# Masking nine of 32 key tiles by matmul instead of by multiplication in a two-layer graph attention kernel

**Profiler page.** The page is one execution under the profiler, slowest core; times in us unless marked ns, Lnnn a source line. Parts: engine busy times, 40 slices in busy tenths (PEclk is TensorE's granted clock), DMA queues, the critical chain, the costliest instruction groups (busy, mean ns, idle before and its releaser), DMA issues.

```text
span 3175.0 us, 49528 instructions
## 1 busy us (share of the span) xinstructions
PE 2821.5 (89%) x16576; PEld 1007.8 (32%) x16576; DVE 2329.6 (73%) x2377; ACT 1502.1 (47%) x1440; POOL 1997.1 (63%) x818
## 2 busy tenths in 40 slices
PE   7879999998998888988898898898889889888887
PEld 3435555554443222222222222222222222222222
DVE  7873333333444799888888888878888888888886
ACT  3442222222222555565555555555555655555553
POOL 0200000001222899989989979988998998998896
PEclk9989999998999999999999999999999999999998
DMA  7235555541001000100100100010010010001000
GB/s 202 83 105 189 191 191 199 199 144 70 30 37 67 4 4 17 41 11 11 32 24 4 41 24 4 17 39 13 5 37 24 4 41 24 4 17 38 14 1 20
DMA packets 95141, 176.53 MB, mean 56 GB/s; under 512 B 27728, under 2 KB 44112, under 8 KB 93904
## 3 DMA queue, kind: packets, MB, share of 16 engines
q1 hardware_dynamic: 94928, 173.83, 16.3%
HBM read 127.14 MB, written 46.66 MB: 55 GB/s over the span
## 4 chain that ended last, share of the span: by engine, by line
PE 41%; issue 37%; POOL 12%; DVE 6%; ACT 3%; DMA 1%; POOLq 1%; SPq 0%; DVEq 0%; ACTq 0%
PE score L1096 14%; POOL work L482 11%; PE bank L1205 7%; PE score L1153 5%; PE score L1188 5%; DVE work L1004 3%; PE score L1141 3%; PE score L1195 3%; ACT score L644 2%; PE bank L1077 1%; PE score L1077 1%; PE score L1062 1%; POOL work L478 1%; DVE nodes L800 1%; POOLq L475 1%
## 5 line engine op out<-in xcount | busy, mean ns | idle before, releaser
L482 POOL TENSOR_TENSOR work<-work 128x1024 f32<-128x1024 f32 x704 | 1836.2, 2608 | 135.1 <-DVE work L1004 82.9
L644 ACT ACTIVATE score<-score,small 128x1024 f32<-128x1024 f32 x1024 | 1181.1, 1175 | 875.6 <-PE score L1188 871.0
L1004 DVE TENSOR_TENSOR work<-score,wide 128x1024 f32<-128x1024 f32 x1024 | 1217.5, 1215 | 253.0 <-POOL work L482 120.9
L1205 PE MATMUL bank<-work,nodes 128*64 128x512 f32 x4096 | 1023.0, 615 | 23.2 <-DVE work L1004 23.1
L1188 PE MATMUL score<-wide 64*128 64x512 f16 x6144 | 799.9, 381 | 243.4 <-DVE work L1004 240.0
L464 POOL TENSOR_TENSOR wide<-wide 128x512 bf16 (+1 forms) x64 | 66.4, 1039 | 782.0 <-issue 588.3
L1188 PEld LDWEIGHTS score<-wide 64*128 64x128 f16 x6144 | 239.9, 94 | 975.2 <-issue 406.5
L1096 PE MATMUL score<-wide,work 128*128 128x512 f16 x2048 | 490.4, 380 | 22.9 <-issue 15.4
L1205 PEld LDWEIGHTS bank<-work,nodes 128*64 128x64 f32 x4096 | 240.7, 137 | 561.5 <-issue 334.3
L957 DVE TENSOR_TENSOR work<-work 128x1024 f32<-128x1024 f32 x192 | 385.5, 2008 | 6.6
L731 DVE TENSOR_SCALAR work<-work 128x1024 bf16<-128x1024 f32 x128 | 88.1, 693 | 285.5 <-DMA work<-in_adj_dram 198.0
(11 more groups left out here) (105 smaller groups left out, 1395.3 us busy)
## 6 DMA issues: line engine op xcount, KB each, us to landing
work<-in_adj_dram SPq DMA_DIRECT2D x128, 512.0 KB, 6.1
adjt_dram<-work SPq DMA_DIRECT2D x32, 512.0 KB, 2.7
wide<-adjt_dram SPq DMA_DIRECT2D x32, 512.0 KB, 4.5
nodes<-in_x_dram SPq DMA_DIRECT2D x8, 1024.0 KB, 13.5
work<-in_x_dram SPq DMA_DIRECT2D x32, 256.0 KB, 2.7
x_dram<-nodes SPq DMA_DIRECT2D x32, 256.0 KB, 2.0
q_dram<-wide SPq DMA_DIRECT2D x32, 256.0 KB, 2.0
wide<-q_dram SPq DMA_DIRECT2D x32, 256.0 KB, 2.6
```

Of the source, the lines that this page charges most:

```text
L482: nc.gpsimd.tensor_tensor(pool_sum, pool_sum, prob[:, k % PB, :, :], ALU.add).then_inc(pool_added, 1)
L644: nc.scalar.activation(sc, sc, ACT.Exp, bias=neg_shift, scale=alpha).then_inc(s_exp, 1)
L1004: nc.vector.tensor_tensor(prob[:, k % PB, :, :].rearrange("p h (t n) -> p h t n", t=TB), score[at % SB][:, :, :].rearrange("p h (t n) -> p ...
L1205: last = nc.tensor.matmul(bank[6][e * HD:(e + 1) * HD, :], nodes[:, kt, (2 * r + e) * HD:(2 * r + e + 1) * HD], prob[:, k % PB, e, :], sta ...
```

**Starting point.**

- Median of three runs (lowest, highest): 3171.56 us (3170.04, 3174.8)
- Profiled execution: its time, its span: 3176.75 us, 3175.0 us
- Busy, share of the span: TensorE / VectorE / ScalarE / GpSimd: 89% / 73% / 47% / 63%
- Attention stage, 1900 to 2200 us: busy us of 300, TensorE / VectorE / ScalarE / GpSimd: 261.93 / 262.43 / 171.72 / 269.72
- Granted TensorE clock in that stretch: 0.99
- Chain of waits over the span: TensorE 41%, issue 37%, GpSimd 12%, VectorE 6%, ScalarE 3%

**Computes.**

```python
def _L1_gnn_ref(node_matrix, adjacency_matrix, Wks, Wqs, Wvs, Wo):
    adj = jnp.maximum(adjacency_matrix, jnp.eye(n))
    keys = jnp.einsum('nj,hjk->hnk', node_matrix, Wks)
    queries = jnp.einsum('nj,hjk->hnk', node_matrix, Wqs)
    values = jnp.einsum('nj,hjk->hnk', node_matrix, Wvs)
    atts = jnp.einsum('hqk,hmk->hqm', queries, keys) / key_dim ** 0.5
    atts = atts - 1e+16 * (1.0 - adj)[None, :, :]
    atts = jax.nn.softmax(atts, axis=-1)
    return jnp.einsum('hqm,hmk,hko->qo', atts, values, Wo)
```

**Change tried.** Nine tiles per pair, all at odd places, now form `OWN`. For these TensorE adds to the finished scores the product of a diagonal matrix holding -2^120 with the mask bytes read as fp8 (`block_out`, four matmuls of 128 rows by 64 columns); the bytes are flipped beforehand, once per query block, by VectorE, so that a missing edge is 2.0 and an edge 0. ScalarE takes the exponential twice, into one of two own buffers for the value product and in place in PSUM. VectorE sums the PSUM copy into `own_sum` with a factor of 64; it no longer writes a masked copy of these tiles. The same factor of 64 goes to the value rows of these tiles when the values are made. The other 23 tiles go as before, through the four buffers and GpSimd. The output projections are placed two after step 20 and two after step 27.

```diff
-OWN = (4, 5, 11, 15, 19, 23, 27, 31)
+OWN = (5, 9, 11, 15, 19, 21, 25, 29, 31)
+BLOCKED = -2.0 ** 120
...
-        after = {20: 0, 23: 1, 26: 2, 29: 3}
+        FLIP = (0, 2, 9, 17)
+        after = {20: (0, 1), 27: (2, 3)}
...
@@ scalar, exps @@
+                    if k % NT in OWN:
+                        place = own_place(k)
+                        used = own_tile(place - OB)
+                        if place >= OB or not first:
+                            act.wait_ge(pv_done, PB + STEPS * qb + used + 1)
+                        nc.scalar.activation(own_prob[place % OB], sc, ACT.Exp, bias=neg_shift, scale=alpha).then_inc(own_exp, 1)
                     nc.scalar.activation(sc, sc, ACT.Exp, bias=neg_shift, scale=alpha).then_inc(s_exp, 1)
...
@@ vector @@
+            def flip(qb, c):
+                dve.wait_ge(mask_in[c], 16 * (qb + 1))
+                for kt in OWN:
+                    if kt // KC == c:
+                        words = mask_words[:, :, kt, :]
+                        nc.vector.tensor_scalar(words, words, -1.0, 257.0 * EDGE_BYTE, ALU.mult, ALU.add).then_inc(flipped, 1)
...
+            def add_own(qb, k, sc):
+                pair = PAIRS * qb + k // NT
+                if k % NT == OWN[0]:
                     dve.wait_ge(den_done, pair + 1)
-                    nc.vector.tensor_tensor(own_sum, prob[:, (r * NT + OWN[0]) % PB, :, :], prob[:, k % PB, :, :],
-                                            ALU.add).then_inc(own_added, 1)
+                    nc.vector.tensor_scalar(own_sum, sc, float(EDGE_BYTE), None, ALU.mult).then_inc(p_masked, 1)
                 else:
-                    dve.wait_ge(own_added, OWN_ADDS * (pair + 1) + n - 1)
-                    nc.vector.tensor_tensor(own_sum, own_sum, prob[:, k % PB, :, :], ALU.add).then_inc(own_added, 1)
+                    dve.wait_ge(p_masked, STEPS * (qb + 1) + own_tile(own_place(k) - 1) + 1)
+                    nc.vector.scalar_tensor_tensor(out=own_sum, in0=sc, scalar=float(EDGE_BYTE), in1=own_sum,
+                                                   op0=ALU.mult, op1=ALU.add).then_inc(p_masked, 1)
...
@@ tensor @@
+            def block_out(qb, k, buf):
+                r, kt = k // NT, k % NT
+                if r == 0:
+                    pe.wait_ge(flipped, len(OWN) * qb + OWN.index(kt) + 1)
+                    settled(pe)
+                for e in range(2):
+                    for f in range(2):
+                        cols = slice(f * HD, (f + 1) * HD)
+                        last = nc.tensor.matmul(score[buf][cols, e, :], blocker[:, cols], mask_float[:, :, kt, :], start=False, stop=True)
                 last.then_inc(s_ready, 1)
...
@@ tensor, values @@
-                pe.wait_ge(p_masked, STEPS * (qb + 1) + k + 1)
+                if kt in OWN:
+                    place = own_place(k)
+                    pe.wait_ge(own_exp, len(OWN) * PAIRS * qb + place + 1)
+                    p = own_prob[place % OB]
+                else:
+                    pe.wait_ge(p_masked, STEPS * (qb + 1) + k + 1)
+                    p = prob[:, shared_place(k) % PB, :, :]
...
@@ tensor, attention @@
                     for a in range(at, at + TOGETHER):
                         slot_free(qb, first, a)
                         place(qb, first, a)
+                    if ring[at + 1][0] == "scores" and ring[at + 1][1] % NT in OWN:
+                        block_out(qb, ring[at + 1][1], (at + 1) % SB)
                     for a in range(at - TOGETHER, at):
                         gather(qb, first, a)
```

More of the change, by code:

```diff
@@ L63 @@
 PB = 4
-OWN = (4, 5, 11, 15, 19, 23, 27, 31)
+OB = 2
+OWN = (5, 9, 11, 15, 19, 21, 25, 29, 31)
 SHARED = [k for k in range(N // P) if k not in OWN]
+BLOCKED = -2.0 ** 120
 KB = 1024
@@ L129, in graph_layers @@
         mask = part(wide, 64 * KB, 16 * KB, U8).rearrange("p (t k n) -> p t k n", t=TB, k=NT)
-        qs = [part(wide, at * KB, 2 * KB, FP16).rearrange("p (s n) -> p s n", s=2) for at in (92, 94, 84, 86)]
+        qs = [part(wide, at * KB, 2 * KB, FP16).rearrange("p (s n) -> p s n", s=2) for at in (92, 94, 80, 82)]
+        own_prob = [part(wide, at * KB, 4 * KB, F32).rearrange("p (h n) -> p h n", h=2) for at in (84, 88)]
         prob = part(work, 0, PB * 4 * KB, F32).rearrange("p (b h n) -> p b h n", b=PB, h=2)
+        mask_float = part(wide, 64 * KB, 16 * KB, FP8).rearrange("p (t k n) -> p t k n", t=TB, k=NT)
+        mask_words = part(wide, 64 * KB, 16 * KB, mybir.dt.uint16).rearrange("p (t k n) -> p t k n", t=TB, k=NT)
         pool_sum = part(work, 16 * KB, 4 * KB, F32).rearrange("p (h n) -> p h n", h=2)
@@ L143, in graph_layers @@
         loops = sb("loops", [P, P], U8)
+        blocker = part(work, 44 * KB, 256, BF16)
+        vscale = part(work, 44 * KB + 256, 128, F32)
         diag = sb("diag", [P, 2, P], U8)
@@ L190, in graph_layers @@
         c_cast, c_tr, c_adjt, c_mm, c_acc = (sem(n) for n in ("c_cast", "c_tr", "c_adjt", "c_mm", "c_acc"))
+        blocker_ready, flipped, own_exp = sem("blocker_ready"), sem("flipped"), sem("own_exp")
         loops_ready, diag_made, diag_out = sem("loops_ready"), sem("diag_made"), [sem(f"diag_out{u}") for u in range(2)]
@@ L207, in graph_layers @@
         divided, ot_high = sem("divided"), sem("ot_high")
-        pool_added, own_added, sums_joined = sem("pool_added"), sem("own_added"), sem("sums_joined")
+        pool_added, sums_joined = sem("pool_added"), sem("sums_joined")
         o_copied, rden_done, ot_done, wo_done, out_ready = (sem(n) for n in ("o_copied", "rden_done", "ot_done", "wo_done", "out_ready"))
@@ L211, in graph_layers, with shared_place, own_place, shared_tile @@
         out_stored = [sem(f"out_stored{b}") for b in range(2)]
-        CONSTS = 8
+        CONSTS = 8 + len(OWN)
         PRODUCTS = [(a, b, c) for c in range(FC) for a, b in ((0, 0), (0, 1), (1, 0))]
         STEPS = PAIRS * NT
-        POOL_ADDS, OWN_ADDS = len(SHARED) - 1, len(OWN) - 1
-        def added(kt):
-            return max((OWN if kt in OWN else SHARED).index(kt), 1)
+        POOL_ADDS = len(SHARED) - 1
+        def shared_place(k):
+            return k // NT * len(SHARED) + SHARED.index(k % NT)
+        def own_place(k):
+            return k // NT * len(OWN) + OWN.index(k % NT)
+        def shared_tile(place):
+            return place // len(SHARED) * NT + SHARED[place % len(SHARED)]
+        def own_tile(place):
+            return place // len(OWN) * NT + OWN[place % len(OWN)]
+        assert len(SHARED) * PAIRS % PB == 0 and len(OWN) * PAIRS % OB == 0 and all(k % 2 for k in OWN)
+        FLIP = (0, 2, 9, 17)
         JOIN, SUM_UP, INVERT, DIVIDE, HIGH, LOW = 1, 3, (6, 8, 10, 13), 14, 16, 17
-        after = {20: 0, 23: 1, 26: 2, 29: 3}
+        after = {20: (0, 1), 27: (2, 3)}
         ring = []
@@ L232, in graph_layers @@
             ring.append(("scores", k))
-            if k in after:
-                ring.append(("output", after[k]))
+            for r in after.get(k, ()):
+                ring.append(("output", r))
         TOGETHER = 2
-        assert len(ring) % SB == 0 and len(ring) % TOGETHER == 0 and len(after) == TB
+        assert len(ring) % SB == 0 and len(ring) % TOGETHER == 0
         def projected(g, idx, s):
@@ L439, in _ @@
             nc.gpsimd.memset(esplit[:, :, 2, :], 0.0).then_inc(e_zero, 1)
-            pool.wait_ge(zeroed, 2)
+            nc.gpsimd.memset(vscale[:, :], 1.0).then_inc(zeroed, 1)
+            pool.wait_ge(zeroed, 3)
+            for kt in OWN:
+                nc.gpsimd.memset(vscale[:, kt:kt + 1], float(EDGE_BYTE)).then_inc(consts_ready, 1)
             for m in (identf, identb):
@@ L477, in _ @@
                             pool.wait_ge(sums_joined, pair + 1)
-                            nc.gpsimd.tensor_tensor(pool_sum, prob[:, (r * NT + SHARED[0]) % PB, :, :], prob[:, k % PB, :, :],
-                                                    ALU.add).then_inc(pool_added, 1)
+                            nc.gpsimd.tensor_tensor(pool_sum, prob[:, (shared_place(k) - 1) % PB, :, :],
+                                                    prob[:, shared_place(k) % PB, :, :], ALU.add).then_inc(pool_added, 1)
                         else:
                             pool.wait_ge(pool_added, POOL_ADDS * (pair + 1) + n - 1)
-                            nc.gpsimd.tensor_tensor(pool_sum, pool_sum, prob[:, k % PB, :, :], ALU.add).then_inc(pool_added, 1)
+                            nc.gpsimd.tensor_tensor(pool_sum, pool_sum, prob[:, shared_place(k) % PB, :, :], ALU.add).then_inc(pool_added, 1)
         @block.scalar
@@ L607, in project @@
                     settled(act)
-                    nc.scalar.copy(nodes[:, bass.ds(t, 1), :].rearrange("p o d -> p (o d)"), bank[2 + j % 2]).then_inc(d_vout, 1)
+                    nc.scalar.activation(nodes[:, bass.ds(t, 1), :].rearrange("p o d -> p (o d)"), bank[2 + j % 2], ACT.Copy,
+                                         scale=vscale[:, bass.ds(t, 1)]).then_inc(d_vout, 1)
                 for idx in range(8):
```

(44 more changed lines are left out.)

**Predicted.** The prediction took TensorE (61 us a pair) and GpSimd (57.4 us plus about 2 us) as limits after the change; with 2.5 us of stalls a pair takes 63.5 us, 32 x 3.6 = 115 us less: 3055 us, range 3005 to 3120 us.

**After the run.** Faster: a run takes 4.8% less time than it did.

The changed kernel takes 3018.6 us (3017.46 to 3018.99, four runs), against 3170.8 us (3167.37 to 3174.8) for the kernel before: ratio 0.9519, 95% interval 0.9502 to 0.9535.

What follows compares the result with a forecast made beforehand.

Steps and rivals of the forecast that it cites:

- the flips: On VectorE, flipping the mask bytes was to cost well under 1 us a pair.
- TensorE becomes the limit: Attention stage after the change: TensorE at 61 us a pair and GpSimd at 57.4 us plus about 2 us become the limits.
- TensorE's bare pace: Attention steps on TensorE: left alone, two steps take 3.27 us, so its own need is 52.3 us for 16 such repeats.
- The rival: Attention, TensorE: added matmuls not abreast, about 0.9 us a tile, and 1.90 us a step true need: 3230 us; slower 0.09.
- TensorE's need: Attention stage, per pair: 56.4 us before the change plus 4.5 us for the masking matmuls, 61 us in all.
- stalls: Attention stage, per pair: some 2.5 us of standing still left after the change, making a pair 63.5 us.
- GpSimd's addition: GpSimd's sums in the attention stage: 23 additions of 2.61 us per pair, 60 us.
- GpSimd's new need: GpSimd's sums after the change: 22 additions remain per pair, 57.4 us, plus about 2 us for the join.
- TensorE's waits: Attention stage before the change: TensorE stands still for 191 us, waiting for masked tiles to free score slots.
- one addition less on GpSimd: GpSimd's sums per pair: the change takes one of 23 additions away, leaving 57.4 us.
- buffers that reach further: Attention stage: the four buffers reach further because only 23 of 32 tiles use them; no separate size given.

**Why the prediction was right in its direction and range, and too small.**

**Main cause.** In the kernel before, VectorE's additions of two SBUF tiles and GpSimd's additions shut each other out: a VectorE addition of 1.22 us took 2.0 us in the mean and up to 3.4 us, a GpSimd addition of 2.36 us took up to 3.5 us. GpSimd's stream, lengthened by this, set the pace in the plain pairs, those without output products: of 63.8 us between two joins of the sums (where VectorE adds GpSimd's sum to its own, once a pair) it stood still for 1.3 us. The change sums the own tiles from PSUM, and both stand at their bare lengths, 1.22 and 2.36 us. Putting only this into the kernel before (sums of unmasked exponentials from PSUM) gave 3003 us, 166 us less than before; taking only this out of the changed kernel (sums from SBUF again) gave 3178 us, as slow as before. Masking by TensorE is what makes it possible, since the sum from PSUM must find masked exponentials there; it is a cost and not the gain: without its four matmuls per tile the changed kernel took 2981 us, 37 us less, and without the flips of the mask bytes 2984 us, 34 us less.

**Right: TensorE becomes the limit.** The prediction took TensorE's bare pace, 3.27 us for two steps, and not its recorded busy time of 1.90 us a step, as its need. In plain pairs after the change the chain of waits holds TensorE alone, and the second pair of a block takes 56.5 us: 16 x 3.27 us + 9 x 0.40 us for the masking + about 1.1 us for the denominators = 57.0 us. The rival, that recorded busy time is true need and the new matmuls do not run abreast (3230 us), is wrong on both points: four matmuls of 64 columns added 0.40 us and not 0.9 us; and with the masking matmuls left out the second pair of a block took 52.9 us, 55.7 us with a quarter of a block's output products, where 1.90 us a step, which has these products in it, would make 60.8 us.

**Mis-sized, the term that made the forecast too small: TensorE's need.** The prediction put 61 us of TensorE work and 2.5 us of stalls on a pair, 63.5 us; measured over whole blocks it is 61.7 us (246.7 / 4). The stalls were about right in the mean but not in place: plain pairs have next to none (56.5 to 57.3 us), and the first pair of a block takes 76.1 us where 56.5 us and four output products of 2.8 us make 67.7 us, which is 8.4 us a block or 2.1 us a pair. The need was too high: 56.5 + 11.2 / 4 = 59.3 us and not 61, more than half of it because the masking takes 0.40 us a tile and not 0.5 us (0.9 us a pair). It foretold 3.6 us less per pair; 152 / 32 = 4.75 us came.

**Mis-read: GpSimd's addition.** 2.61 us was taken as its price, and 57.4 us as GpSimd's new need. The price was 2.36 us; the rest was waiting for VectorE, which the profile counts inside the instruction. Its need after is 51.9 us. This did not spoil the sum, because TensorE needs more. But the prediction did not see what held the kernel before: by its count the engines needed 52, 56 and 60 us where a pair took 67 us, and it put the gain down to TensorE's waits, one addition less on GpSimd and buffers that reach further. The time fell into the range because TensorE's need after the change, which holds the changed kernel, was nearly right; the reason for the gain was not foreseen, and to that extent the agreement is luck.

Short additions on GpSimd alone would not have been enough. With the sums from PSUM and VectorE's time filled up again by reciprocals that go nowhere, GpSimd's additions were all short and the kernel took 3130 us, only 40 us less than before; GpSimd then stood still for 5.8 us between two joins of plain pairs, mostly waiting for VectorE. So VectorE stood close behind GpSimd, and the change shortens both. How far the two losses add or hide each other is not settled by these runs, since the reciprocals stand at other places of the pair than the additions did.

**Mis-sized: the flips.** The prediction put them at "well under 1 us a pair", without a number behind it. Left alone one takes 0.21 us, and 40 of 72 took that; the other 32 lasted until the end of a GpSimd addition that was running as they began, 16 of them 2.3 to 2.4 us. In all they hold VectorE 59 us, or 1.9 us a pair, and they come in bunches ahead of the maskings of a block's first pair. Without them the kernel took 34 us less, 1.1 us a pair.

**A minor part of the gain:** that the value products of the own tiles no longer wait for VectorE is worth 14 us; with that wait put back the changed kernel took 3032 us.

**Open.** No run takes apart the ninth own tile, the other places of the own tiles and the new places of the output products. Without the flips a block's first pair still took 71.2 us, where plain pair and output products add up to 67.7 us; what the other 3.5 us are is not shown.

**What to carry to other kernels.**

When one instruction on one shape has a mean well above its lowest time, look at lowest, median and highest before using the mean as a price: here 2.61 us was 2.36 us of work and time shut out by the other engine. Then look for the engine whose stream has no break: here GpSimd's, which stood still for 1.3 us of 63.8 us. Where VectorE and GpSimd run side by side for long, let VectorE read a large operand from PSUM where the data can be had there; this paid for 115 us of extra TensorE work (288 x 0.40 us). And count a small preparing operation by where it stands: 72 flips of 0.2 us, 15 us of work, held VectorE for 59 us, because 32 of them stood behind a running GpSimd addition, and the kernel took 34 us less without them.

**What was not expected of the hardware.**

- A uint16 VectorE operation with one SBUF input of 256 elements per partition takes 0.21 to 0.23 us where no GpSimd addition is running as it begins (40 of 72), and 0.6 to 2.4 us, until that addition ends, where one is (32 of 72); VectorE's sums and maskings with one operand in PSUM, 1.22 us, neither wait (1.20 to 1.23 us in the changed kernel) nor slow GpSimd (383 of its additions overlap the sums, with a mean of 2358 ns). The Trainium skill's page "SBUF — State Buffer" states under "Who interferes with whom" that `tensor_scalar` can take the shared port in its faster modes; the 32 lengthened flips agree.
- The time shut out is counted as busy: VectorE's busy time between the first and the last join, 57.5 us per pair before, was 51.7 us once the sums came from PSUM, with the same number of instructions.
- fp8 mask bytes as the moving operand against bf16 weights, in four matmuls of 128 rows by 64 columns and 512 elements, add 0.40 us to a sequence of other matmuls at a granted clock of 0.99 to 1.00, that is at the upper of its two levels.
